# Cross-attention with three-term products: four heads on 128 rows, and the first layer norm inside its block

## The diff under test

A head's scores are now the sum of three partial products instead of four (24 rows and two shift rows within 32), so four heads of a group stand on 128 rows of one key tile. Two heads share a half of 64 rows; the queries of each stand in columns of their own, with zeros on the rows of the other, so that a step's scores are two products of 512 columns. The keys of groups 0 and 1 are made by products ("G", 0 and 1) and only the others' placed by DMA. The M tiles alternate between two banks, one a half, and are no longer interleaved with the score products. The scores start 3 units after a group's M units. The layer norm and the turning of the first context move into the block, the context is read with 12 rows of it to a partition, weights are loaded from ScalarE's queue, and GpSimd's fills stand ahead of its other work.

```diff
-TERM_ROWS = (0, HD1, QUAD, QUAD + HD1)
+TERMS = 3
+Q_LOW, K_LOW = 1, 2
+SHIFT_ROW = TERMS * HD1
...
-SLOTS = 4
-UNITS_PER_GROUP = QP * TB * (KCH - 1) + 1
-SHIFT_AT, LEAD, VALUES_AFTER = 0.5, 6, 0.6
-SHIFT_ROWS_IN = 16 * 2
-
-PLACES = {("H", 0): (-2.8, 2.8), ("Q", 0): (0.1,), ("G", 0): (-3.0, -1.5, 1.6, 9.2), ("G", 1): (3.6, 5.6, 7.2, 9.5),
-          ("K", 0): (1.2, 3.2, 4.6, 6.3), ("Glow", 0): (-2.0, 0.6, 2.6), ("Glow", 1): (4.4, 6.6, 8.4), ("Klow", 0): (2.3, 4.2, 5.4),
-          ("V", 0): (10.3, 11.3, 12.3, 13.6), ("T", 1): (14.3, 14.8, 15.3, 15.8), ("K", 1): (16.2, 16.6, 17.2, 17.6),
-          ("Klow", 1): (16.9, 17.4, 17.9), ("V", 1): (20.8, 24.8, 28.8, 32.8)}
-
-SPARE = "TKVNWFHGQ"
+KEY_TILES = 4
+DIRECT = 2
+TOPS = 2 * (2 * TB * (KCH - 1) + 1)
+STEPS = TOPS // 2
+LEAD = 3
+SHIFT_AT, VALUES_AFTER = 0.3, 1.1
+SHIFT_ROWS_IN = 16 * QH
+
+PLACES = {("T", 0): (-8.0, -7.9, -7.8, -7.7), ("X", 0): (-4.6, 0.3), ("H", 0): (-4.0, 3.3),
+          ("G", 0): (-7.0, -6.0, 0.1, 2.1), ("Glow", 0): (-5.5, -3.2, 1.1),
+          ("G", 1): (8.8, 10.1, 11.3, 12.3), ("Glow", 1): (9.6, 10.9, 11.9), ("Q", 0): (3.8,),
+          ("K", 0): (4.8, 5.8, 6.8, 7.8), ("Klow", 0): (5.3, 6.3, 7.3),
+          ("V", 0): (13.6, 14.3, 15.0, 15.6), ("T", 1): (20.7, 22.7, 24.7, 26.7),
+          ("K", 1): (29.7, 32.7, 35.7, 38.7), ("Klow", 1): (31.2, 34.2, 37.2), ("V", 1): (46.7, 50.7, 55.7, 59.7)}
+
+SPARE = "TXKVNWFHGQ"
...
-    step_at = [UNITS_PER_GROUP + LEAD + s for s in range(NGRP * KT + 4)]
-    events = [(float(m), ("M", *divmod(m, UNITS_PER_GROUP))) for m in range(NGRP * UNITS_PER_GROUP)]
+    step_at = [STEPS + LEAD + s for s in range(NGRP * KT + 4)]
+    events = [(m / 2, ("M", *divmod(m, TOPS))) for m in range(NGRP * TOPS)]
...
-        events.append(((g + 1) * UNITS_PER_GROUP + SHIFT_AT, ("F", g, 0)))
+        events.append(((g + 1) * STEPS + SHIFT_AT, ("F", g, 0)))
...
-        events.append((step_at[s] + 0.2, ("scores", s, 0)))
+        events.append((step_at[s] - 0.2, ("scores", s, 0)))
...
-        self.k4 = [s.sb(f"k4_{i}", [P, QP, NK], F32R) for i in range(SLOTS)]
-        self.q4 = [s.sb(f"q4_{i}", [P, H1 // 2, S], F32R) for i in range(B)]
+        self.k4 = [s.sb(f"k4_{i}", [P, NK], F32R) for i in range(KEY_TILES)]
+        self.q4 = [s.sb(f"q4_{i}", [P, NQ, 2, S], F32R) for i in range(B)]
...
+    def load_first(self, act):
+
+        e, d = self.e, self.k.dram
+        act.dma_start(self.wk[0:DC, :], d["L0_xattn_wk"]).then_inc(e["wk_in"], 16)
+        act.dma_start(self.wk[DC:DC + 1, :], d["L0_xattn_bk"].rearrange("(a d) -> a d", a=1)).then_inc(e["wk_in"], 16)
+        act.dma_start(self.wq[:], d["L0_xattn_wq"]).then_inc(e["wq_in"], 16)
+        act.dma_start(self.bq_row[:], d["L0_xattn_bq"].rearrange("(a d) -> a d", a=1)).then_inc(e["wq_in"], 16)
...
-            sp.dma_start(self.ctx_rows[b][:, 0:KT - 1, :], rows[0:full, :].rearrange("(t p) c -> p t c", p=P)).then_inc(self.ctx_in[b], 16)
+            sp.dma_start(self.ctx_rows[b][:, 0:KT - 1, :], rows[0:full, :].rearrange("(p t) c -> p t c", p=P)).then_inc(self.ctx_in[b], 16)
...
+    def place_keys(self, eng, g, half, part):
+
+        src = (self.k_hi, self.k_lo)[part][g // NQ]
+        for j in range(2 * half, 2 * half + 2):
+            row = (QH * (g % NQ) + j) * HD1
+            for t in ((K_LOW,) if part else (0, 1)):
+                eng.dma_start(self.k4[g % KEY_TILES][QUAD * j + t * HD1:QUAD * j + (t + 1) * HD1, :].bitcast(F32),
+                              src[row:row + HD1, :].bitcast(F32)).then_inc(self.k4_in[g % KEY_TILES][half], 16)
...
+    def place_queries(self, eng, parts, b, half):
+
+        first = DIRECT if b == 0 else 0
+        for j in range(2 * half, 2 * half + 2):
+            for t in range(TERMS):
+                src = parts[t == Q_LOW][:, b * S:(b + 1) * S].rearrange("(h j d) n -> j d h n", h=NQ, j=QH)
+                eng.dma_start(self.q4[b][QUAD * j + t * HD1:QUAD * j + (t + 1) * HD1, first:NQ, j % 2, :].bitcast(F32),
+                              src[j, :, first:NQ, :]).then_inc(self.q4_in[b][half], 16)
...
+        score = [s.ps(f"score{i}", [P, 2 * BANK]) for i in range(2)]
+        side = [s.ps(f"side{i}", [P, BANK]) for i in range(2)]
         o_ps = s.ps("o", [P, BANK])
-        side = [s.ps(f"side{i}", [P, BANK]) for i in range(3)]
+        spare = s.ps("spare", [P, BANK])
...
+        def placed(eng, g, half):
+
+            if g >= KEY_TILES:
+                eng.wait_ge(score_full, KT * (g - KEY_TILES + 1))
             else:
-                eng.wait_ge(score_full, KT * (g - SLOTS + 1))
-            if g == NQ:
-                eng.wait_ge(klo_done, 2 * KCH)
+                eng.wait_ge(a.e["k4_filled"], KEY_TILES - DIRECT)
...
+            pool.wait_ge(xn_done, B)
+            pool.wait_ge(a.e["rows_done"], 2 * DIRECT)
+            for i in range(DIRECT, KEY_TILES):
+                pool.memset(k4[i][:].bitcast(F32), 1.0).then_inc(a.e["k4_filled"], 1)
+                pool.wait_ge(a.e["k4_filled"], i - DIRECT + 1)
+            pool.memset(q4[0][:, DIRECT:NQ].bitcast(F32), 0.0).then_inc(a.e["q4_zeroed"], 1)
+            pool.wait_ge(a.e["q4_zeroed"], 1)
             pool.memset(v9[0][:], 1.0).then_inc(a.e["v9_filled"], 1)
-            pool.wait_ge(q_stored, 32)
-            pool.wait_ge(a.e["q4_zeroed"], 1)
-            a.place_queries(pool, q_parts, 0, 1)
-            pool.wait_ge(a.e["k4_filled"], 1)
...
-            pe.wait_ge(a.e["weights_in"], a.WEIGHTS)
+            pe.wait_ge(a.e["made"], 1)
+            a.keep_warm(pe, side[0], 14)
...
+                half, i, qt, part = top_tile(c)
+                at, width = (BANK * part, BANK) if part < KCH - 1 else (NK - REST_W, REST_W)
...
+                if TOPS * n + c >= 2:
+                    pe.wait_ge(max_done, TOPS * n + c - 1)
...
+                rows = slice(HALF * half, HALF * (half + 1))
+                for j, (t, side_of) in enumerate([(qt, i)] if i is not None else [(t, i) for t in range(TB) for i in range(2)]):
+                    mm = pe.matmul(side[half][:, j * width:(j + 1) * width], q4[n // NQ][rows, n % NQ, side_of, t * P:(t + 1) * P],
+                                   k4[n % KEY_TILES][rows, at:at + width], start=True, stop=True)
...
+                for half in range(2):
+                    rows = slice(HALF * half, HALF * (half + 1))
+                    mm = pe.matmul(score[step % 2][0:n, half * BANK:(half + 1) * BANK], k4[g % KEY_TILES][rows, t * P:t * P + n],
+                                   q4[g // NQ][rows, g % NQ].rearrange("p i s -> p (i s)"), start=True, stop=True)
...
-            def tops_and_scores(u, bank, step):
-
-                tops(u, bank, 0)
-                may_score(step)
-                score(step, 0, 1)
-                score(step, 1, 1)
-                score(step, 0, 0)
-                tops(u, (bank + 1) % len(side), 1)
-                score(step, 1, 0).then_inc(score_full, 1)
...
+                    for i in range(2):
+                        dve.scalar_tensor_tensor(out=q4[0][:, c, i, :], in0=src[:, 0:S], scalar=a.sides[:, i:i + 1], in1=a.q_masked[c][i][:].bitcast(F32),
+                                                 op0=ALU.mult, op1=ALU.subtract).then_inc(first_q_done, 1)
...
+                    dve.wait_ge(max_full, TOPS * n + c + 1)
+                    half, i, qt, part = top_tile(c)
+                    if i is not None:
+                        to, from_ = maxima[n % 2][:, qt, 2 * half + i, part:part + 1], side[half][:]
+                    else:
+                        to = maxima[n % 2][:, :, 2 * half:2 * half + 2, part]
+                        from_ = side[half][:, 0:2 * TB * REST_W].rearrange("p (t i w) -> p t i w", t=TB, w=REST_W)
+                    dve.tensor_reduce(to, from_, X, ALU.max).then_inc(max_done, 1)
...
-            layer_norm(k, "ln1", before=a.first_columns, beside=a.more_columns)
```

More of the change, by code:

```diff
@@ L355 @@
[L355 to L401, removed]
@@ new lines, with key_rows @@
+    QUERIES_PLACED = 16 * 2 * TERMS
+    def key_rows(self, dve):
+        dve.wait_ge(self.e["rows_zeroed"], 3)
+        dve.wait_ge(self.e["wk_in"], self.FIRST_KEYS)
+        for h in range(DIRECT):
+            to = self.wk_rows[:, h, :].rearrange("p (j c) -> p j c", j=QH)
+            src = self.head_columns(self.wk, h).unsqueeze(2).broadcast_to([DC + 1, QH, TERMS, HD1])
+            dve.tensor_copy(to[:, :, 0:TERMS * HD1].rearrange("p j (t d) -> p j t d", d=HD1), src)
+            dve.memset(to[DC:DC + 1, :, SHIFT_ROW:SHIFT_ROW + 2], 1.0).then_inc(self.e["rows_done"], 1)
@@ new lines, in query_rows @@
+    def query_rows(self, dve):
+        dve.wait_ge(self.e["wq_in"], self.FIRST_QUERIES)
+        for h in range(DIRECT):
+            for weight, rows in ((self.wq, self.wq_rows), (self.bq_row, self.bq_rows)):
+                to = rows[:, h, :].rearrange("p (j c) -> p j c", j=QH)
+                src = self.head_columns(weight, h).unsqueeze(2).broadcast_to([weight.shape[0], QH, TERMS, HD1])
```

(188 more changed lines are left out.)

297 lines of the change are left out of this document (125 added, 172 removed).

## What the kernel has to compute

```python
q = (x @ wq + bq).reshape(B, Sq, H, D).transpose(0, 2, 1, 3)
k = (y @ wk + bk).reshape(B, -1, H, D).transpose(0, 2, 1, 3)
v = (y @ wv + bv).reshape(B, -1, H, D).transpose(0, 2, 1, 3)
scores = jnp.einsum('bhqd,bhkd->bhqk', q, k) / jnp.sqrt(jnp.asarray(D, x.dtype))
attn = jax.nn.softmax(scores, axis=-1)
out = jnp.einsum('bhqk,bhkd->bhqd', attn, v)
...
x = x + jnp.tanh(g_xattn[0]) * _L0_xattn_ref(_layernorm(x, axis=-1), ctx_768, ...)
x = x + jnp.tanh(g_ffn[0]) * _L0_ffn_ref(_layernorm(x, axis=-1), ...)
x = x + jnp.tanh(g_xattn[1]) * _L1_xattn_ref(_layernorm(x, axis=-1), ctx_768, ...)
x = x + jnp.tanh(g_ffn[1]) * _L1_ffn_ref(_layernorm(x, axis=-1), ...)
```

## Where the time went without the edit

| what | us |
|---|---|
| median of the timed runs | 516.29 |
| the profiled execution's span, slowest core | 506.2 |
| first M tile, first exponential, last exponential start at | 18.35, 62.85, 203.6 |
| busy TensorE, VectorE, ScalarE, GpSimd over the whole span | 418.4, 328.4, 277.6, 140.2 |
| VectorE's maxima, 208 of them | 126.0 |
| ScalarE's exponentials, 104 of them | 106.3 |

### One profiled run, no edit

One profiled execution on the slowest core, in us unless ns is written; L12 is line 12 of the kernel. 1 busy time (PEld: TensorE's weight loads), 2 busy tenths in 40 slices (PEclk: granted clock), 3 DMA queues, 4 the chain that ended last, 5 costly groups with the idle time before them and its releaser, 6 DMA issues. The chain is left out here.

```text
span 506.2 us, 8734 instructions; the slowest of 8 cores (496.5 to 506.2 us)
## 1 busy us (share of the span) xinstructions
PE 418.4 (83%) x3211; PEld 291.3 (58%) x3211; DVE 328.4 (65%) x729; ACT 277.6 (55%) x532; POOL 140.2 (28%) x185
## 2 busy tenths in 40 slices
PE   8895999999899999579989858966359988378986
PEld 7333555554455543358878747954237776246875
DVE  4379678999799940365466565635976535995435
ACT  2362577878677889344343333435456745449543
POOL 3439626524320000140000140005762011780000
PEclk9798899999899999769999977996799999788999
DMA  5322525325212000195000000000000000000000
GB/s 93 91 45 53 87 65 122 78 55 126 61 18 58 2 3 1 51 280 150 24 1 2 0 1 1 2 1 0 0 1 1 1 2 1 0 0 1 2 1 22
DMA packets 20956, 19.02 MB, mean 38 GB/s; under 512 B 13199, under 2 KB 18376, under 8 KB 20914
## 3 DMA queue, kind: packets, MB, share of 16 engines
q1 hardware_dynamic: 17202, 12.06, 9.5%
q0 software_dynamic: 3712, 6.41, 6.1%
HBM read 11.84 MB, written 0.79 MB: 25 GB/s over the span
## 5 line engine op out<-in xcount | busy, mean ns | idle before, releaser
L906 DVE TENSOR_REDUCE a1m_maxima<-a1m_side 128x1 f32<-128x512 f32 (+1 forms) x208 | 126.0, 665 | 19.4 <-PE a1m_side L674 18.9
L848 ACT ACTIVATE a1m_probs<-a1m_score 128x1024 f32<-128x1024 f32 (+1 forms) x104 | 106.3, 1025 | 29.3 <-PE a1m_score L737 28.7
L674 PE MATMUL a1m_side<-a_k,a_q 64*128 64x512 f32 (+1 forms) x256 | 76.0, 419 | 4.0 <-DMA a_k<-a_k_lo 3.5
L737 PE MATMUL a1m_score<-a_q,a_k 64*128 64x256 f32 (+1 forms) x416 | 73.8, 311 | 0.0
L768 PE MATMUL a1m_o<-a1m_probs,a_v 128*9 128x256 f32 (+1 forms) x832 | 65.1, 385 | 2.8 <-ACT a1m_oT L855 1.3
L674 PEld LDWEIGHTS a1m_side<-a_k,a_q 64*128 64x128 f32 x256 | 39.2, 189 | 47.1 <-issue 23.7
L737 PEld LDWEIGHTS a1m_score<-a_q,a_k 64*128 64x128 f32 (+1 forms) x416 | 46.9, 183 | 7.9 <-issue 7.9
L1994 ACT ACTIVATE arena<-tr_score,tr_bias_s,tr_q_factor_s 128x128 f32<-128x128 f32 (+1 forms) x64 | 30.1, 496 | 3.3 <-DVE tr_bias_s L2070 3.2
L338 POOL DMA_DIRECT2D a_k<-a_k_hi x28 | 14.3, 519 | 60.3 <-ACT a1m_shift_rows L823 53.0
L1818 POOL TENSOR_TENSOR tr_part_a_s<-tr_qk_rows_s,t_rot_a 128x512 f32<-128x512 f32 x16 | 23.9, 1518 | 18.5 <-ACT tr_qk_rows_s L1980 15.5
L161 POOL MEMSET ln_power<- 128x4 f32 x4 | 0.4, 104 | 101.4 <-POOLq L91 101.3
(11 more groups left out here) (316 smaller groups left out, 934.0 us busy)
## 6 DMA issues: line engine op xcount, KB each, us to landing
arena<-in_L_ffn_W_dram POOLq DMA_DIRECT2D x16, 128.0 KB, 4.0
t_wqkv<-in_L_ffn_wqkv_dram SPq DMA_DIRECT2D x2, 768.0 KB
a_k<-a_k_hi SPq DMA_DIRECT2D x28, 50.0 KB
a_k<-a_k_hi POOLq DMA_DIRECT2D x28, 50.0 KB, 2.4
a_k<-a_k_lo POOLq DMA_DIRECT2D x28, 50.0 KB, 3.5
a_k<-a_k_lo SPq DMA_DIRECT2D x28, 50.0 KB
m_w<-in_L_ffn_W_dram SPq DMA_DIRECT2D x1, 1364.0 KB, 7.4
a_ctx<-in_ctx_dram SPq DMA_DIRECT2D x2, 576.0 KB
```

The costliest lines, as they stand in the source:

```text
L674: mm = pe.matmul(side[bank][:, j * width:(j + 1) * width], q4[b][rows, h0 // 2 + p, qt * P:(qt + 1) * P], k4[n % SLOTS][rows, p, at:at + w ...
L737: return pe.matmul(score_ps[step % 2][0:n, cols], k4[g % SLOTS][rows, p, t * P:t * P + n], q4[b][rows, h0 // 2 + p, :], start=True, stop=True)
L848: act.activation(probs[step % NPB][0:n, :], score_ps[step % 2][0:n, :], ACT.Exp, scale=float(HD1) ** -0.5).then_inc(probs_done, 1)
L906: dve.tensor_reduce(to, from_, X, ALU.max).then_inc(max_done, 1)
```

## On the chip

Slower: a run takes 11.1% more time than it did.

The changed kernel takes 568.77 us (four runs, 567.72 to 569.77) against 514.8 us for the kernel before (508.71 to 517.4), a ratio of 1.111 (95% interval 1.103 to 1.120). In some runs of any of these kernels one die's cores show a lower granted clock and take some per cent longer, so that ratios are taken here from the other runs, and 1.111 is not quite the ratio of the two medians. The profiled execution's span is 566.1 us on its slowest core, 59.9 us more than before, and 59.3 us of it lie in the first cross-attention: the last exponential starts at 262.9 us and not at 203.6.

A forecast was written before the change was run, and what follows sets the result against it. It took the start without score work, then M units saturating VectorE and TensorE, as the bound. -20 at the start and +13 behind gave -7 cautiously, -13 to -15 with gaps; it settled on -12: 504 us, range 491 to 514.

The forecast's parts named there:

- everything behind it grow by 13: After the first exponential: 88 units for 85 +1, second context's work +5, bank refills +5, shift +2.
- The start shrinks by 20 us: Up to the first exponential: earlier first M tile -5, cast -6, less lead 4, second context some 5; exponential near 42.
- A shift has about 3 us; +2: At group ends: about 3 us of splitting, turning and laying by DMA; up to half a us a group shows, +2.
- Two banks for three, no interleaving: 0.06 us a unit, +5: M units beside scores: TensorE must refill a bank within one maximum, 0.06 us a unit, +5.
- The second context's work among the steps: +5: Second context's work, moved out of the start, now stands among saturated units: +5 us.
- the halved weight loads buy little: TensorE's weight loads: halving them gains little, as they are hidden now; no size given.
- The rival that it named: Every group waits for its shift, a unit takes 1.37 + 0.25 us, 88 cost 22 us: 520 us; slower by over 1%: 0.08.

## Review

### Why the prediction was wrong

The prediction said 504 us, faster; the kernel takes 568.8, slower by 54. What it said of the removed costs held in the main. What it said of the new order of the work did not. It let the start, up to the first exponential, shrink by 20 us and everything behind it grow by 13; on the slowest cores the start grew by 6.1 us (62.85 to 68.94), and the exponentials took 53.3 us more from first to last (140.7 to 194.0).

**The main cause.** The change also re-arranged the M tiles, the tiles of scores from which VectorE takes each query's maximum: the two of a unit half a unit apart and not together, two PSUM banks for three, and three units of lead in place of six between the tiles of a group (four heads of a sequence) and its scores. Each takes time from TensorE or makes it wait, and each gives time back when undone. Six units of lead alone: 568.8 to 550.8 us. Both tiles of a unit back to back, alone: to 553.6. Three banks were not run alone; on top of six units of lead and eleven products that only keep TensorE busy (552.8 us) they took it to 537.9, and the pairs on top of that to 518.9. These edits together take back 49.9 us of the 54; with them the kernel is 1.5% above the one before, an interval (0.998 to 1.032) that includes no difference. So the three-term products, the 512-column scores and the layer norm in the block, together, neither gain nor lose much; they were not run one by one, and the last kernel still has the eleven added products and 2 us more work on VectorE.

**"The start shrinks by 20 us."** No other single term failed by so much, 26 us. Its parts are there: the first M tile starts at 14.75 us (18.35 before, 13 forecast), the cast of 6.26 us takes 0.17, three units and the second context's work have left the start. But the first exponential comes at 68.9 us and not at 42. The prediction took the pace of the old opening, 13 units from 18.35 to about 43 us; in the new one they took from 14.75 to about 56. There TensorE's granted clock is at 0.50, a pair of 512-column products takes 2.07 us where such a pair took 1.02 at 1.00 (at 9.97 us of the same trace), and M tiles that had run two at a time on the two halves of the array run one by one, 0.79 us each, between products that use the whole array. With the pairs alone a unit went from 4.36 to 3.34 us, and the first exponential from about 70 to 55 to 63 us. Even with all the edits it starts at 53.4 to 55.6 us on seven cores, where the forecast, with the 4 us of lead put back, would have been 46: the clock is still low there until about 60 us. The clock was not in the sum at all: the prediction cited TensorE as nearly full but never asked what the new order does to it when its tiles are spread.

**"A shift has about 3 us; +2."** Mis-sized by nine times. The shift is the row of maxima that has to lie under the queries before a group's scores can start; it is split, turned, copied and laid by four DMAs instead of two, whose issues alone take 2.55 us, behind placements of keys on the same queue. At the worst group end those issues began at 121.91 us, when the placements' had ended, and the scores at 126.38. TensorE's weight loads waited 4.7 us for it there and 12.1 us over the seven group ends, and the clock was low for 24 and 17 us around two of the waits. Six units of lead took the waits to 0.6 us and the time down by 18.0 us, although they put three more units into the slow opening.

**"Two banks for three, no interleaving: 0.06 us a unit, +5."** The direction was right and the size was not: a unit at full clock with nothing else in it takes 1.43 us, and 1.21 us with three banks, and the run with them was 14.9 us faster. The gap shows ahead of the maxima as 0.27 us in each pair of units. The reading that fits it, not tested by itself, is that TensorE can refill a bank only once its maximum is taken, and is by then in a product of scores or values.

**"The second context's work among the steps: +5", "the halved weight loads buy little".** The last was right: a step of the tail, where only scores and values run, takes 0.98 us by the starts of its score products (256.58 to 257.56) in place of about 1.09, some 2 us in all. The first was not isolated. In the kernel with all edits the exponentials take from 55.6 to 207.3 us on one core, 151.7 us, where they took 140.7 before (62.9 to 203.6), and what the earlier start gains is given back there; how much of that is the second context's was left open.

**The rival that it named**, that every group waits for its shift and a unit takes 0.25 us longer, ending at 520 us, went the right way, with the 0.08 of "slower by over 1%" behind it, and was too small: from the first exponential to the last a step took (262.9 - 68.9) / 103 = 1.88 us, against 1.37 before. It kept the whole gain at the start, which did not come. Behind the start its 0.25 us a unit was below the 0.34 us by which the median step grew even at full clock (1.23 to 1.57), and it had nothing for the lower clock, at which 22 steps of the slowest core began and took 2.46 us each on average.

### What to carry to other kernels

Where products use half of the array's rows, count pairs and not products: two on opposite halves, issued back to back, cost one (0.79 us here), and spreading them among products that use the whole array doubles them. Where other half-array products stand beside them, as the score products do in the steps at full clock here, pairing them gained next to nothing (median step 1.57 us without, 1.65 with, on two banks). Size a lead (the work between a result and its first use) by the whole chain that it hides, to the landing of the last DMA behind whatever else is in its queue, and look at the group end with the most traffic, as an engine that takes work in order passes one wait on to all the others. When a change re-times TensorE's work, read the granted clock of each stage before and after, since at its lower level a product there can take twice as long (2.07 us against 1.02 for a pair of 512 columns), and a lost microsecond costs more than itself.

### What the runs showed of the hardware

The clock can stay at its lower level while the profile has TensorE busy nearly all the time: 9.70 of 10 us from 30 to 40 us, at 0.50, with products of the identity ahead of it or without. Eleven such products, which filled two gaps ahead of the first M tile, held it at 1.00 only until about 22 us. With M tiles in pairs it came back for a while on five of eight cores, and with those products, three banks and the longer lead besides, six cores kept it at 1.00 to 32 us and longer. What exactly decides it, and which of those edits keeps it, stays open. The Trainium skill ("TensorE: Matmul & The Clock Gate", section "What's actually happening") says that the throttled state is the default and that activity releases it; the two levels agree with this case's granted clock, 0.50 and 1.00, but a busy share read from the profile is here no measure of that activity.

Two products on opposite halves of the rows take 0.79 us together at the lower clock, the same as one alone. The Trainium skill ("TensorE: Matmul & The Clock Gate", section "Part 3: Packing small matmuls — row/col tiling") says that small products on different row groups of the array run at the same time; the trace agrees.

In the kernel before, a cast of eight values a row took 6.26 us, from 43.82 to 50.08, while GpSimd filled three tiles in SBUF, the last of them done at 50.06 (48.40 and 1.66 us of filling). With the fills done before 20 us it took 0.17. The three fills in the kernel before:

```profile
43.95 2.77 POOL L328 MEMSET a_k<- 128x3202 f32 x1
46.65 1.80 POOL L604 MEMSET a_q<- 128x2048 f32 x1
48.40 1.66 POOL L605 MEMSET a_v<- 128x1872 f32 x1
```

The Trainium skill ("SBUF — State Buffer", section "Who interferes with whom") says that VectorE's copies and casts can enter modes that share a port pair with GpSimd, where one fully blocks until the other is done; by that rule it would wait for the fills, and the trace agrees, over three fills in a row.
